# Writing out the remaining loops of a two-layer attention and experts kernel as straight text

## Chip, cores and metric

One core of one Trainium2 chip. The metric is the device time of one execution in microseconds, the median of several runs. Engines are called PE (TensorE matmuls; PEld its weight loads), DVE (VectorE), ACT (ScalarE), POOL (GpSimd) and SP (SyncE, which here only issues transfers); SPq is SP's queue of issues.

## What is computed

The input is x of 32 x 256 x 128 float32. The reference, cut to what matters:

```python
xn = layernorm(x)
x = x + attn0(xn) + ffn0(xn)
#   attn0: positions added, 16 heads of 8, softmax(QK^T) V, Wo, residual, layer norm
#   ffn0:  probs = softmax(xn @ Wg), 8 experts; each expert takes its 1024 best tokens
#          (top_k over all 8192); a token's output is weight * gelu(xn @ W1[e]) @ W2[e]
xn = layernorm(x)
x = x + attn1(xn) + ffn1(xn)
#   attn1: linear attention with random features (exp of projected q and k), 16 heads
#   ffn1:  two cycles of 6 routed and 2 shared gated experts, with RMS norm
```

## The kernel before

All data of a token stays in one core. The 8192 tokens lie as 64 tiles of 128 rows. The kernel has five blocks, one after the other, with a barrier of all engines between two of them. Inside a block every engine has its own instruction stream, written by hand, and the streams meet in semaphores: an instruction adds 1 (a DMA 16) when it is done, and another engine waits for a count. There is no scheduler; the order of the text is the order of the work. To let a loop run, waits inside it compare with a value worked out from the loop's index, and addresses that move with the index come from registers too.

1. `norm_block` (L157) normalises x in 8 chunks of 8 tiles, turns them and makes the router's logits. `over_chunks` (L146) runs on PE, DVE, ACT and POOL: first chunk, then a loop of 3 iterations of two chunks, then the rest. SP (L196) loads x in a loop of 3 iterations with two loads each, waiting for the load two before; behind the loop it loads the weights, 32 tiny pieces of biases (L207), and fills the experts' slots in DRAM with zeros (L214); it waits for these at L217.
2. `choice_block` (L316) finds each expert's threshold, the 1024th largest probability. The search fixes two bits of a float in each of 15 iterations (L393 on DVE, L482 on PE): DVE counts for three candidates (L398), PE sums the counts over the partitions (L484), DVE turns the sum into a digit (L402 to L406). Everything waits for the step before. The helper `Chain` puts a wait behind each step.
3. `attention_block` (L536) handles 32 batches of 256 tokens in a pipeline of periods (`over_periods`, L506). A period has 8 slots; in slot u each engine does its share for up to five batches at once: t (finish), b (scores and weighted values), r (row maxima), p and f (projections, split). Four periods stand in front of the loop, 14 iterations of two periods are in it (L516), four periods behind. SP's own loop (L769) has 15 iterations of two batches: it writes the split projections to DRAM, reads them back stacked and spreads the keys. The lines that the prediction names: L987 (PE turns the maxima), L830 (DVE folds them into the queries), L975 and L813 (PE makes score rows, DVE reduces them to maxima), L909 (ACT's exponentials), L996 and L1011 (scores, weighted values).
4. `expert_block` (L1088) runs the routed experts over 23 slot tiles of 512 tokens. `over_slot_tiles` (L1073): one tile in straight text, 10 iterations of two tiles (L1081), the rest in straight text. For each tile PE makes the hidden layer with three products (L134 to L136), turns the next tile (L1171) and multiplies the one before by w2 (L1188); ACT and DVE split into upper and lower parts (L1208, L1230 to L1236); DVE copies y (L1242). SP issues per tile the load of its rows (L1131), of w1 (L1135), of w2 (L1142) and the store of y (L1148); two of these need the tile's expert, which is read from SBUF into a register (L1126).
5. `second_block` (L1256), the second layer, is straight text already (`over_runs`, L1398, is a Python loop).

`carry_wait` (L124) is an empty semaphore step that holds a wait on its engine in front of the next instruction. The waits of the search, the pattern of all loops:

```python
with dve.Fori(0, STEPS) as i:
    own = Chain(dve, bits_own, i * 6)
    ...
    dve.wait_ge(summed, i + 1 + BASE)
    ...
    dve.wait_ge(bits_own, i * 6 + 6 + BASE)
```

Of the kernel before, what the change touches and what calls it, by code (L numbers as in the profile page):

```python
# [27 lines left out]
BATCH = 32  # L28
TILES = BATCH * SEQ // P
GROUP = 4  # L30
CHUNK = 8
# [47 lines left out]
def field(core, name):  # L79
    if name in COLUMN:  # L80
        at, width = COLUMN[name]
        return core.pack[:, at:at + width]
    at, width = COLUMN_0[name]
    return core.pack_0[:, at:at + width]
# [39 lines left out]
def carry_wait(core, eng):  # L124


    eng.sem_inc(core.passed, 1)
# [18 lines left out]
def over_chunks(eng, first, body, last):  # L146

    halves = TILES // CHUNK // 2
    first(Chunk(0, 0))
    with eng.Fori(0, halves - 1) as i:  # L150
        body(Chunk(i, 0), Chunk(i, 1))
        body(Chunk(i, 1), Chunk(i + 1, 0))
    body(Chunk(halves - 1, 0), Chunk(halves - 1, 1))
    last(Chunk(halves - 1, 1))


def norm_block(nc, core, x_dram, pack_dram, slots_in):  # L157

    with ExitStack() as ctx:
# [26 lines left out]
        @block.sync  # L186
        def _(sp):
            x_rows = x_dram.rearrange("(t p) d -> p t d", p=P)

            def load(c):  # L190
                sp.dma_start(core.x[:, tiles_of(c), :], x_rows[:, tiles_of(c), :]).then_inc(x_in[c.par], 16)

            sp.dma_start(core.pack[:, 0:FIRST], pack_dram[:, 0:FIRST]).then_inc(w_first, 16)
            load(Chunk(0, 0))
            load(Chunk(0, 1))
            with sp.Fori(0, TILES // CHUNK // 2 - 1) as i:  # L196
                for par in range(2):
                    sp.wait_ge(x_in[par], 16 * i + 16 + BASE)
                    carry_wait(core, sp)
                    load(Chunk(i + 1, par))  # L200
            sp.dma_start(core.pack_0[:, :], pack_dram[:, PACK:PACK + HELD_0]).then_inc(w_in, 16)
            sp.dma_start(core.pack[:, FIRST:PACK], pack_dram[:, FIRST:PACK]).then_inc(w_in, 16)
            for name, to in (("bq", core.bq), ("bk", core.bk)):
                for j in range(4):
                    for g in range(4):
                        at = PACK + COLUMN_0[name][0] + g
                        sp.dma_start(to[32 * j + g:32 * j + 32:4, :],  # L207
                                     pack_dram[32 * j:32 * j + HD, at:at + 1],
                                     allow_slow_non_contiguous=True).then_inc(b_in, 16)
            sp.wait_ge(zero_ready, 1 + BASE)  # L210
            fills = slots_in[0:SLOTS, :].rearrange("(p r) d -> p (r d)", p=P)
            for u in range(FILLS):
                to = slice(u * (SLOTS // FILLS), (u + 1) * (SLOTS // FILLS))
                sp.dma_start(fills[:, to], zero[:, :]).then_inc(filled, 16)  # L214
            sp.wait_ge(w_in, 32 + BASE)
            sp.wait_ge(b_in, 16 * 32 + BASE)
            sp.wait_ge(filled, 16 * FILLS + BASE)  # L217
# [98 lines left out]
def choice_block(nc, core):  # L316
# [6 lines left out]
    with ExitStack() as ctx:  # L323
# [42 lines left out]
        STEPS = VALUE_BITS // 2  # L366

        @block.vector
        def _(dve):
# [20 lines left out]
                c.step(dve.memset(bits_i[:, m:m + 1], (m + 1) << (VALUE_BITS - 2)))  # L390
            c.step(dve.memset(bit_f[:, :], float(1 << (VALUE_BITS - 2))))
            dve.wait_ge(vec, c.n + BASE)
            with dve.Fori(0, STEPS) as i:  # L393
                own = Chain(dve, bits_own, i * 6)
                own.link(dve.tensor_tensor(cand_i[:, :], best_i[:, :].broadcast_to([P, DIGITS]), bits_i[:, :],
                                           ALU.bitwise_or))
                for m in range(DIGITS):
                    dve.tensor_scalar(junk[:, m, :], pt[:, :], cand_i[:, m:m + 1].bitcast(F32), 0.0, ALU.is_ge, ALU.add,  # L398
                                      accum_out=count[:, m:m + 1]).then_inc(counted, 1)
                own.step(dve.tensor_scalar(bits_i[:, :], bits_i[:, :], 2, None, ALU.logical_shift_right))  # L400
                dve.wait_ge(summed, i + 1 + BASE)
                own.link(dve.tensor_scalar(over_cap[:, :], ps_n[:, 0:DIGITS], float(CAP), 0.0, ALU.is_ge, ALU.add,  # L402
                                           accum_out=digit[:, :]))
                own.link(dve.tensor_scalar(hit_i[:, :], digit[:, :], bit_f[:, 0:1], None, ALU.mult))
                own.step(dve.tensor_tensor(best_i[:, :], best_i[:, :], hit_i[:, :], ALU.bitwise_or))
                own.step(dve.tensor_scalar(bit_f[:, :], bit_f[:, :], 0.25, None, ALU.mult))  # L406
                dve.wait_ge(bits_own, i * 6 + 6 + BASE)
# [66 lines left out]
        @block.tensor  # L474
        def _(pe):
            same = field(core, "same_expert")
            pe.wait_ge(probs_ready, 1 + BASE)
            for q in range(4):
                last = pe.transpose(ps[:, q * P:(q + 1) * P],
                                    probs[:, 16 * q:16 * q + 16, :].rearrange("p t e -> p (t e)"), ident)  # L480
            last.then_inc(turned, 1)
            with pe.Fori(0, STEPS) as i:  # L482
                pe.wait_ge(counted, DIGITS * i + DIGITS + BASE)
                pe.matmul(ps_n[:, 0:DIGITS], same, count[:, :], start=True, stop=True).then_inc(summed, 1)  # L484
            pe.wait_ge(counted1, 1 + BASE)
            pe.matmul(ps_n[:, 0:1], same, count[:, 0:1], start=True, stop=True).then_inc(summed1, 1)
            pe.wait_ge(chosen, 1 + BASE)
            for m in range(2):
                last = pe.transpose(ps[:, m * P:(m + 1) * P], wide[:, m, :], ident)
            last.then_inc(back, 1)  # L490
            pe.wait_ge(tied_ready, 1 + BASE)
            pe.matmul(ps[:, :], field(core, "before"), flat(tied), start=True, stop=True)
            pe.matmul(ps_n[:, :], field(core, "ones"), flat(tied), start=True, stop=True).then_inc(ranked, 1)
            pe.wait_ge(picked, 1 + BASE)
            pe.matmul(ps[:, :], field(core, "before"), flat(work), start=True, stop=True)
            pe.matmul(ps_n[:, :], field(core, "ones"), flat(work), start=True, stop=True).then_inc(placed, 1)
# [9 lines left out]
def over_periods(eng, slot):  # L506


    def period(b, at=lambda n: Batch(n, n % 2, n // 2), steady=False):
        near = [at(b + d) if steady or 0 <= b + d < BATCH else None for d in (-1, 0, 1, 2, 3)]  # L510
        for u in range(8):
            slot(u, *near)

    for b in (-3, -2, -1, 0):
        period(b)
    with eng.Fori(0, (BATCH - 4) // 2) as i:  # L516
        for par in (1, 0):
            period(2 - par, lambda n: Batch(2 * i + n, n % 2, i + n // 2), steady=True)
    for b in range(BATCH - 3, BATCH + 1):
        period(b)  # L520
# [15 lines left out]
def attention_block(nc, core, slots_in, stack):  # L536
# [9 lines left out]
    with ExitStack() as ctx:  # L546
# [16 lines left out]
        halves = sb("a_halves", [P, 2, 2, SEQ], F32R)  # L563
# [156 lines left out]
        def _(sp):  # L720
# [27 lines left out]
            def prepare(n, par, first=False):  # L748
                write(n, 0)
                sp.wait_ge(qs_in, 48 * n + BASE)  # L750
                carry_wait(core, sp)
                write(n, 1)
                if not first:
                    spread(n - 1, 1 - par, 1)
                    sp.wait_ge(kz_in[0], 64 * n - 64 + BASE)
                    carry_wait(core, sp)
                    sp.wait_ge(kz_in[1], 64 * n - 64 + BASE)
                    carry_wait(core, sp)
                read(n, 0, ks[:, par], (0, 1, 0), ks_in)
                sp.wait_ge(qm_ready, 2 * n - 2 + BASE)  # L760
                carry_wait(core, sp)
                read(n, 1, qs[:, par], (0, 0, 1), qs_in)
                sp.wait_ge(ks_in, 48 * n + 48 + BASE)
                carry_wait(core, sp)
                spread(n, par, 0)

            prepare(0, 0, first=True)
            prepare(1, 1)
            with sp.Fori(0, BATCH // 2 - 1) as i:  # L769
                for par in range(2):  # L770
                    prepare(2 * i + 2 + par, par)
            spread(BATCH - 1, 1, 1)
# [300 lines left out]
def over_slot_tiles(eng, slot):  # L1073


    def around(c, at=lambda n: SlotTile(n, n % 2, n // 2), steady=False):
        slot(*[at(c + d) if steady or 0 <= c + d < SLOT_TILES else None for d in (-1, 0, 1, 2)])

    around(0)
    pairs = (SLOT_TILES - 3) // 2  # L1080
    with eng.Fori(0, pairs) as i:  # L1081
        for u in (1, 2):
            around(u, lambda n: SlotTile(2 * i + n, n % 2, i + n // 2), steady=True)
    for c in range(2 * pairs + 1, SLOT_TILES + 1):
        around(c)
# [1135 lines left out]
```

## Time and profile before

| | us |
|---|---|
| median of 3 runs | 2103.97 (2103.58 to 2104.86) |
| the profiled execution | 2104.69 |
| its span, first to last instruction | 2102.4 |

Granted TensorE clock over the span: 0.963 of full speed. The profile is of one execution. Its rows give, for an instruction or a run of them, the start in us from the span's start, the time in us, the engine, the line and the operation with output and input tiles; what stands in brackets is idle time of that engine just before, and what ended it. Register, branch and semaphore instructions run in the engines' sequencers and have no row.

### The profile page before, as it was taken

What the parts mean: (1) busy time and instruction counts of PE and PEld (TensorE: products, weight loads), DVE (VectorE), ACT (ScalarE), POOL (GpSimd) and SP (SyncE); (2) the same over time, 40 slices, a digit from 0 to 9 for tenths busy, and PEclk for the clock granted to TensorE, in tenths of its full rate; (3) what the DMA queues carried; (4) which work ended last, traced back from release to release, by engine and by line L of the source; (5) the groups of instructions that cost most, each with busy time, mean ns of one, the idle gap of its engine ahead of it and who ended that gap; (6) DMA issues with size and microseconds to landing.
All of it is one profiled execution on the core that took longest, in us unless ns stands there. A gap on an engine that the chain in (4) does not pass through costs nothing.

```text
span 2102.4 us, 42854 instructions
## 1 busy us (share of the span) xinstructions
PE 1788.6 (85%) x12976; PEld 1329.1 (63%) x12976; DVE 1759.3 (84%) x3794; ACT 1155.3 (55%) x1854; POOL 572.8 (27%) x803
## 2 busy tenths in 40 slices
PE   7121999999999996893999999999999999899997
PEld 6110565556555564673777777877777777677775
DVE  6565788888888884342999999999999999999997
ACT  3000455555555554340766676766767666767675
POOL 3002244544454444003113031221221211312210
PEclk9985899999999998896999999999999999999999
DMA  6101333333333330562233333333333323333322
GB/s 230 42 0 42 105 108 109 100 101 102 111 103 98 105 108 14 152 175 55 82 93 90 95 95 95 100 92 92 86 102 85 107 80 98 87 96 87 101 83 69
DMA packets 162663, 198.38 MB, mean 94 GB/s; under 512 B 18704, under 2 KB 105712, under 8 KB 162272
## 3 DMA queue, kind: packets, MB, share of 16 engines
q1 hardware_dynamic: 158368, 188.17, 30.8%
q0 software_dynamic: 4160, 8.53, 1.6%
q8 instruction: 71, 1.16, 0.2%
q14 instruction: 64, 0.52, 0.1%
HBM read 125.15 MB, written 54.53 MB: 85 GB/s over the span
## 4 chain that ended last, share of the span: by engine, by line
DVE 21%; PE 18%; issue 7%; ACT 4%; DMA 3%; POOL 1%; SPq 0%; DVEq 0%; POOLq 0%; ACTq 0%
PE s_ps_d L2029 6%; DVE s_gh L1659 5%; DVE s_gh L1669 4%; DVE s_h L1674 3%; PE s_ps_c L1943 2%; DMA s_rows<-kq_dram 2%; DVE s_fmax L1694 2%; PE s_ps_u L134 1%; ACT s_h L1811 1%; DMA kq_dram<-s_kq_hi 1%; PE s_ps_u L136 1%; PE s_ps_u L135 1%; PE s_ps_n L1975 1%; DVE s_h L1665 1%; PE s_ps_c L1934 1%
## 5 line engine op out<-in xcount | busy, mean ns | idle before, releaser
L813 DVE TENSOR_REDUCE a_mx<-a_ps_a 128x2 f32<-128x512 f32 x512 | 328.2, 682 | 74.1 <-PE a_ps_a L975 70.3
L909 ACT ACTIVATE a_ex<-a_ps_s 128x1024 f32<-128x1024 f32 x256 | 262.0, 1024 | 185.3 <-PE a_ps_s L996 182.2
L2029 PEld LDWEIGHTS s_ps_d<-pack,s_h 128*128 128x128 f32 x2048 | 255.5, 191 | 99.3 <-DVE s_h L1674 56.0
L2029 PE MATMUL s_ps_d<-pack,s_h 128*128 128x128 f32 x2048 | 281.4, 280 | 36.3 <-DVE s_h L1674 21.4
L1811 ACT ACTIVATE s_h<-s_ps_u,s_half_ub 128x512 f32<-128x512 f32 x256 | 176.1, 688 | 175.7 <-PE s_ps_u L136 175.1
L1816 ACT ACTIVATE s_th<-s_ps_g,s_half_b 128x512 f32<-128x512 f32 x256 | 175.1, 684 | 69.7 <-PE s_ps_g L136 43.6
L975 PE MATMUL a_ps_a<-a_kz,a_qs 128*128 128x512 f32 x512 | 186.8, 430 | 23.0 <-DMA a_kz<-a_ks 12.6
L996 PE MATMUL a_ps_s<-a_qm,a_kz 128*128 128x256 f32 x1024 | 191.6, 309 | 0.0
L1659 DVE SCALAR_TENSOR_TENSOR s_gh<-s_ps_g,s_gate_b,s_h 128x512 f32<-128x512 f32 x256 | 190.2, 743 | 1.3 <-ACT s_h L1811 1.2
L1011 PE MATMUL a_ps_o<-a_ex,a_vs 128*32 128x256 f32 x2048 | 163.6, 391 | 3.4 <-ACT a_ex L909 1.3
L1694 DVE TENSOR_REDUCE s_fmax<-s_ps_c 128x16 f32<-128x1024 f32 x128 | 155.3, 1213 | 9.4 <-PE s_ps_c L1943 9.4
L1696 DVE TENSOR_TENSOR s_feat<-s_ps_c,s_fmax 128x1024 f32<-128x1024 f32 x128 | 156.7, 1224 | 4.4
L996 PEld LDWEIGHTS a_ps_s<-a_qm,a_kz 128*128 128x128 f32 x1024 | 142.9, 190 | 18.8 <-issue 15.6
L1669 DVE SCALAR_TENSOR_TENSOR s_gh<-s_th,s_gh 128x512 f32<-128x512 f32 x192 | 142.2, 740 | 6.5
L1674 DVE TENSOR_TENSOR s_h<-s_gh,s_wide_w 128x512 f32<-128x512 f32 x192 | 132.8, 692 | 6.5
L1822 ACT ACTIVATE s_feat<-s_feat 128x1024 f32<-128x1024 f32 x128 | 134.4, 1050 | 0.0
L975 PEld LDWEIGHTS a_ps_a<-a_kz,a_qs 128*128 128x128 f32 x512 | 89.6, 192 | 56.3 <-ACT a_full L903 18.9
L134 PE MATMUL s_ps_g<-s_x_hi,s_gate_hi 128*128 128x512 f32 x256 | 122.4, 478 | 3.0 <-DVE s_gh L1659 2.9
L134 PE MATMUL s_ps_u<-s_x_hi,s_up_hi 128*128 128x512 f32 x256 | 123.0, 481 | 0.0
L1943 PE MATMUL s_ps_c<-s_stack_p,s_rows 128*128 128x256 f32 x512 | 94.4, 307 | 21.0 <-DMA s_rows<-kq_dram 13.2
L1518 POOL TENSOR_TENSOR s_res<-x,pack 128x512 f32<-128x512 f32 x16 | 17.6, 1102 | 314.1 <-DVE s_fmax L1694 314.1
L136 PE MATMUL s_ps_u<-s_x_lo,s_up_hi 128*128 128x512 f32 x256 | 101.6, 397 | 0.0
(325 smaller groups left out, 3795.0 us busy)
## 6 DMA issues: line engine op xcount, KB each, us to landing
s_wide_w<-wide_dram SPq DMA_DIRECT2D x192, 256.0 KB, 3.5
s_rows<-kq_dram SPq DMA_DIRECT2D x96, 256.0 KB, 4.1
stack<-a_halves SPq DMA_DIRECT2D x64, 256.0 KB, 2.0
a_kz<-a_ks SPq DMA_DIRECT2D x256, 64.0 KB, 2.1
a_ks<-stack SPq DMA_DIRECT2D x96, 128.0 KB, 2.8
a_qs<-stack SPq DMA_DIRECT2D x96, 128.0 KB, 2.6
kq_dram<-s_kq_hi SPq DMA_DIRECT2D x32, 256.0 KB, 3.7
kq_dram<-s_kq_lo SPq DMA_DIRECT2D x32, 256.0 KB, 3.8
```

The lines of the kernel that those rows point to most:

```text
L134: pe.matmul(out, lh, rh, start=start, stop=False)
L813: dve.tensor_reduce(mx[:, r.par, t, 4 * g + 2 * jp:4 * g + 2 * jp + 2], ps_a[place % 2][:, :].rearrange("p (h k) -> p h k", h=2), AX.X, AL ...
L909: act.activation(ex[:, u % 2], ps_s[u % 2][:, :].rearrange("p (j q) -> p j q", j=4), ACT.Exp).then_inc(exped, 1)
L975: pe.matmul(ps[:, :], qs[:, r.par, g, t * P:(t + 1) * P], kz[:, r.par, g, 2 * jp:2 * jp + 2, :], start=True, stop=True).then_inc(rows_made, 1)
L996: last = pe.matmul(ps_s[u % 2][:, j * SEQ:(j + 1) * SEQ], kz[:, b.par, g, j, kt * P:(kt + 1) * P], qm[:, g, :], start=True, stop=True)
L1659: dve.scalar_tensor_tensor(gh[:, x % 2], ps_g[x % 2][:, :], gate_b[:, x:x + 1], h[:, x % 2], ALU.add, ALU.mult).then_inc(gh_ready, 1)
L1669: dve.scalar_tensor_tensor(gh[:, x % 2], th[:, x % 2], 1.0, gh[:, x % 2], ALU.add, ALU.mult).then_inc(full_ready, 1)
L1674: dve.tensor_tensor(h2[:, x % 2], gh[:, x % 2], wide_w[:, e % WIDE, :], ALU.mult).then_inc(h2_ready, 1)
L1694: dve.tensor_reduce(fmax[:, i % 2, :], ps, AX.X, ALU.max).then_inc(f_own, 1)
L1811: act.activation(h[:, x % 2], ps_u[:, :], ACT.Identity, bias=half_ub[:, x:x + 1], scale=0.5).then_inc(h_ready, 1)
L1816: act.activation(th[:, x % 2], ps_g[x % 2][:, :], ACT.Tanh, bias=half_b[:, x:x + 1], scale=0.5).then_inc(th_ready, 1)
L2029: last = pe.matmul(ps_d[:, tiles(t)], h2[:, x % 2, tiles(t)], step(x)[4], start=x == 0 and t == 0, stop=x == STEPS - 1 and t == GROUP - 1, ...
```

## The change

Every `eng.Fori(...)`, a loop that runs on the chip, becomes a Python `range`, so that the body is emitted once for each value of the index, with constants in place of the registers. Six places:

```diff
 def over_chunks(eng, first, body, last):
-    with eng.Fori(0, halves - 1) as i:
+    for i in range(halves - 1):
         body(Chunk(i, 0), Chunk(i, 1))
         body(Chunk(i, 1), Chunk(i + 1, 0))
...
-            with sp.Fori(0, TILES // CHUNK // 2 - 1) as i:
+            for i in range(TILES // CHUNK // 2 - 1):
                 for par in range(2):
                     sp.wait_ge(x_in[par], 16 * i + 16 + BASE)
...
-            with dve.Fori(0, STEPS) as i:
+            for i in range(STEPS):
                 own = Chain(dve, bits_own, i * 6)
...
-            with pe.Fori(0, STEPS) as i:
+            for i in range(STEPS):
                 pe.wait_ge(counted, DIGITS * i + DIGITS + BASE)
...
-    with eng.Fori(0, (BATCH - 4) // 2) as i:
+    for i in range((BATCH - 4) // 2):
         for par in (1, 0):
             period(2 - par, lambda n: Batch(2 * i + n, n % 2, i + n // 2), steady=True)
...
-            with sp.Fori(0, BATCH // 2 - 1) as i:
+            for i in range(BATCH // 2 - 1):
                 for par in range(2):
                     prepare(2 * i + 2 + par, par)
...
-    with eng.Fori(0, pairs) as i:
+    for i in range(pairs):
         for u in (1, 2):
             around(u, lambda n: SlotTile(2 * i + n, n % 2, i + n // 2), steady=True)
```

The operations, their order, the buffers and the transfers stay. In the experts' tiles the expert's number, and with it the address of its weights, still comes from a register.

## Rows read from the trace of the kernel before

**Rows 1.** The page, part 1: busy us, share of the span, instructions.
```profile
PE 1788.6 (85%) x12976; PEld 1329.1 (63%) x12976; DVE 1759.3 (84%) x3794; ACT 1155.3 (55%) x1854; POOL 572.8 (27%) x803
```

**Rows 2.** Windows: stretch, its us, busy us (xcount) of PE, PEld, DVE, ACT, POOL; clock, DMA.
```profile
225.00:832.00 607.00, 574.47 (x4506) 357.79 (x4505) 502.19 (x1122) 337.38 (x410) 280.48 (x436) 0.99 0.33 98
832.00:955.00 123.00, 93.86 (x598) 79.12 (x598) 47.12 (x94) 42.20 (x70) 2.20 (x4) 0.90 0.54 147
955.00:2102.00 1147.00, 1039.32 (x7594) 830.05 (x7594) 1068.42 (x2062) 748.27 (x1315) 255.74 (x294) 0.98 0.32 89
```

**Rows 3.** Timeline, end of the norm, SP's queue and ACT.
```profile
42.43 8.47 SPq L214 DMA_DIRECT2D slots_in<-n_zero  x8
...
56.48 0.22 ACT L277 ACTIVATE probs<-n_ps_l 128x64 f32<-128x64 f32 x1 [3.19 <-PE n_ps_l L302]
```

**Rows 4.** Waits of SP's queue: in total, times, longest.
```profile
SPq L217 <- DMA slots_in<-n_zero: 9.3, 1, 9.3
```

**Rows 5.** Timeline of DVE in the search: entry, one back edge, exit.
```profile
69.16 0.16 DVE L395 TENSOR_TENSOR c_cand_i<-c_best_i,c_bits_i 128x3 int32<-128x3 int32 x1 [0.26 <-DVE c_bit_f L391]
...
84.78 0.15 DVE L406 TENSOR_SCALAR c_bit_f<-c_bit_f 128x1 f32<-128x1 f32 x1
85.32 0.16 DVE L395 TENSOR_TENSOR c_cand_i<-c_best_i,c_bits_i 128x3 int32<-128x3 int32 x1 [0.39 <-DVE c_bit_f L406]
85.51 0.75 DVE L398 TENSOR_SCALAR_CACHE_REDUCE c_junk<-c_pt,c_cand_i 128x512 f32<-128x512 f32 x1
...
129.44 0.74 DVE L409 TENSOR_SCALAR_CACHE_REDUCE c_junk<-c_pt,c_best_i 128x512 f32<-128x512 f32 x1 [0.22 <-DVE c_bit_f L406]
```

**Rows 6.** Windows, attention: from one batch's first exponential (L909) to the next batch's.
```profile
283.49:302.55 19.06, 18.14 (x144) 11.33 (x143) 16.19 (x37) 10.63 (x14) 8.98 (x15) 1.00 0.34 103
302.55:321.49 18.94, 18.12 (x144) 11.32 (x143) 16.14 (x37) 10.64 (x14) 8.99 (x15) 1.00 0.35 104
```

**Rows 7.** Timeline, attention: the same steps inside the loop and behind it.
```profile
757.31 0.66 PE L987 MATMUL a_ps_o<-pack,a_mrow 128*128 128x128 f32 x4
...
758.09 0.69 DVE L830 TENSOR_TENSOR a_qm<-a_ps_o,a_qs 128x512 fp32r<-128x512 f32 x1
...
776.25 0.66 PE L987 MATMUL a_ps_o<-pack,a_mrow 128*128 128x128 f32 x4
...
776.95 0.69 DVE L830 TENSOR_TENSOR a_qm<-a_ps_o,a_qs 128x512 fp32r<-128x512 f32 x1
```

**Rows 8.** Timeline, experts: SP's issues in straight text (845) and in the loop; PE.
```profile
845.37 0.35 SPq L1142 DMA_DIRECT2D e_w<-pack_dram  x1
845.83 0.59 SPq L1131 DMA_DIRECT2D e_xs<-slots_in  x1
...
884.02 0.49 PE L134 MATMUL e_ps_h<-e_x_hi,e_w_hi 128*128 128x512 f32 x1
...
887.87 0.49 PE L134 MATMUL e_ps_h<-e_x_hi,e_w_hi 128*128 128x512 f32 x1
...
890.41 0.34 SPq L1142 DMA_DIRECT2D e_w<-pack_dram  x1
891.37 0.39 SPq L1131 DMA_DIRECT2D e_xs<-slots_in  x1
...
892.80 0.49 PE L134 MATMUL e_ps_h<-e_x_hi,e_w_hi 128*128 128x512 f32 x1
...
895.23 0.34 SPq L1142 DMA_DIRECT2D e_w<-pack_dram  x1
895.92 0.38 SPq L1131 DMA_DIRECT2D e_xs<-slots_in  x1
...
899.05 0.65 PE L1171 MATMUL e_ps_t<-pack,e_xs 128*128 128x128 f32 x4 [0.79 <-DMA e_xs<-slots_in]
```

**Rows 9.** The page's DMA queues, and a window of the last stage.
```profile
q8 instruction: 71, 1.16, 0.2%
...
1204.40:1237.27 32.87, 31.73 (x236) 25.73 (x236) 31.76 (x59) 23.13 (x42) 9.64 (x10) 1.00 0.36 98
```

## The prediction

> **What bounds the kernel now.** I read the page first. PE is busy for 85% of the span and DVE for 84% [rows 1], so no engine alone is the bound and neither share says what a shorter instruction stream is worth. I then cut the span into stages with the windows view [rows 2]. The last stage, from 955 us on, takes 1147 of 2102 us and holds no loop; the change does not touch it. The loops sit in the norm, the search, the attention (607 us) and the experts' tiles (123 us with their prologue). What a loop costs in each has to be read from the wait that ends last there.
>
> In the **norm** ScalarE's last move starts at 56.48 us, while the SyncE queue still issues fills of the slots until 50.90 us (42.43 + 8.47) [rows 3] and then waits 9.3 us for them to land [rows 4]. So SyncE's queue ends this stage, not the engines that compute.
>
> In the **search** everything is one chain through DVE and a short matmul. Within an iteration a step follows the end of the one it waits for within 0.03 us (L395 ends at 85.48, the next count starts at 85.51), but at the back edge DVE stands idle for 0.39 us between L406 and the next L395 [rows 5].
>
> In the **attention** two batches make one iteration. The batch behind the back edge takes 19.06 us, the one in the middle of the body 18.94 [rows 6]. DVE is busy for 16.2 of these and PE for 18.1: the path changes between the two and ScalarE.
>
> In the **experts** two tiles make one iteration, and PE starts on a tile's product 3.85 us after the one before, then 4.93 us after (884.02, 887.87, 892.80); the longer one holds an idle time that ends with the landing of the next rows [rows 8]. Those loads are issued by SyncE, which issues four transfers a tile one after another.
>
> **The change, part by part.** Every back edge, every loop counter, and the arithmetic that makes wait values and addresses go away. No operation, transfer, buffer or order changes. The profile does not count register and branch instructions, so I price them by comparing the same pair of instructions in a loop and in straight text of this trace.
>
> *Search.* There are 15 iterations, so 14 back edges. I take the gap that a plain chained step has, at most 0.04 us, as what is left: 0.39 - 0.04 = 0.35 us, times 14 = 4.9 us. Leaving the loop costs 0.22 us before L409 and entering it 0.26 us before the first L395 [rows 5], of which 0.18 and 0.22 go. Sum 5.3 us, all on the path, as nothing runs beside it. The bounds are narrow: 4.7 if the chained wait keeps some of it, 5.6. The Trainium skill, in "Advanced Engine Details and Errata", section Control Flow Timing, gives a compare-and-branch as about 108 ns; by that figure alone the 14 edges would be an estimated 1.5 us. The trace has 0.39 us for the edge with what surrounds it, and I go by the trace.
>
> *Norm.* Three iterations on each engine. Their edges on PE, DVE, ScalarE and GpSimd are covered by SyncE's queue, which ends 3.5 us after them (50.90 + 9.3 against 56.7) [rows 3, 4]. If that cover were gone, three edges at 0.35 us on one engine would be 1 us. On SyncE itself the loads of x wait for data, so much of an earlier issue is given back; what remains is the address arithmetic between the last wait and its load, and the exit. Nearest row: in the experts a load behind a back edge starts 0.62 us after the transfer before it, in straight text 0.11 us [rows 8]. So one edge is 0.5 us. I take 0.7 us, with 0 and 1.5 (three edges) as ends.
>
> *Attention.* Two comparisons. A fold (L830) that waits for PE's turned maxima starts 0.78 us after those matmuls in the loop (757.31 to 758.09) and 0.70 us in the straight periods behind it (776.25 to 776.95) [rows 7]: where a wait's value is computed just ahead of it, the wake-up costs some 0.08 us more. This fold stands once a batch at a place where DVE is the one behind: 28 x 0.08 = 2.2 us. The back-edge batch is 0.12 us longer than its neighbour [rows 6]; 14 x 0.12 = 1.7 us, of which a part is the same stall, so 1.2. Sum 3.4 us. The low end is 0.5, if other work takes up these gaps, and not below nothing, as no queue gets an instruction more; the high end is 10: eight slots a batch, each with a wake-up of 0.08 us on the path, give 0.64 us a batch and 18 us, but PE's and DVE's busy times leave most of those hops covered, and I take some four and a half of eight. GpSimd and ScalarE lose register work too; both stand idle for long here (9.0 and 10.6 of 19 us busy) [rows 6], so it is costed at nothing. What hides it is that idle time.
>
> *Experts.* SyncE's L1142 to L1131 leaves 0.11 us between the two transfers in straight text (845.72 to 845.83), 0.35 us in mid-body (895.57 to 895.92) and 0.62 us across the back edge (890.75 to 891.37) [rows 8]. Per pair of tiles that is 0.24 + 0.51 us, and the smaller indices before the stores come on top. The rows of a tile are taken by PE 3.13 us after their load is issued (895.92 to 899.05). So each load moves forward by a quarter to half a microsecond, and PE's idle time of 0.79 us a pair [rows 8] shrinks. Low end: 0.23 us a pair, one of the two. High end: both slots fall to 3.85 us, 8.78 - 7.70 = 1.08 us a pair (8.78 is 884.02 to 892.80). When SyncE gets faster it will next wait for DVE's copy of y, and w1 of the tile, issued behind its rows, can be the last to come. So I take 0.6 us, between the ends: ten pairs, 6.0 us (2.3 to 10.8).
>
> *Added.* Code has to be fetched that was held before: the loops' bodies repeat, straight text does not. The page has 71 packets, 1.16 MB, on one instruction queue, so 16 KB each [rows 9]. The last stage has 7594 matmuls and 7594 weight loads [rows 2]; over 71 packets that is about 210 instructions a packet. The attention's 4506 + 4505 would be some 40 more packets for PE. Its cover is the prefetch, and the last stage shows it: a window of 32.87 us there with code fetched all along has PE at 31.7 and DVE at 31.8 us busy [rows 9]. I cost it at nothing; the second rival has its price.
>
> **Sum**: 5.3 + 0.7 + 3.4 + 6.0 = 15.4 us. The profiled execution took 2104.69 us (span 2102.4 and 2.3 around it), 0.7 us above the median of the runs, 2103.97. 2104.69 - 15.4 = 2089.3, and less the 0.7 us, 2088.6. I forecast **2088.5 us**.
>
> **Rivals.** *Only the chains count* (20%). The search's edges go, but in the attention the freed time is taken up by the path's next wait, and in the experts SyncE just waits for y instead of computing. Then 5.3 + 0.3 + 0.5 + 2.3 = 8.4 us: 2095.5. For it: PE is busy 18.1 of 19 us. Against it: the 0.12 us between neighbours shows that at least the edge is on the path.
> *Code fetches come to stand on the path* (6%, slower). Place: PE in the attention, 40 packets. If each one held PE by 1 us, the loss would be 40 us and the time 2104 - 15 + 40 = 2129. It decides from 15.4 / 40 = 0.39 us a packet on. It could also act through the transfers, where a packet sits in front of a transfer that PE waits for. Against it: the last stage fetches at a like rate and its windows are full [rows 9]. The Trainium skill, in "Runtime: NRT & Kernel Launch", section Instruction fetch mechanics, has the sequencer fetch the next block while the current one runs, the crossing mostly hidden; the trace agrees, with PE at 31.73 of 32.87 us.
> *Everything is given back* (14%, faster still). The experts fall to PE's own 3.85 us (10.8), the attention gives 7, the norm 1.2, the search 5.3: 24.3 us, 2079.7.
> *The change does nothing* (4%), if wait values were already folded into constants or the gains were met by equal losses of transfers late in the last stage: 2104. The 0.39 us speaks against the first.
> My forecast has 56%.
>
> **Numbers.** The bounds of the terms together reach from 4.7 + 0 + 0.5 + 2.3 = 7.5 us to 5.6 + 1.5 + 10 + 10.8 = 27.9 us less, 2096.5 to 2076. The rivals on the faster side lie in it. The range is 2078 to 2097, which leaves the last 2 us of the joint low end and the slower and unchanged cases out. A measurement of this kernel tells a difference from about 0.2% on, 4.2 us, from none. Faster takes the forecast and both faster cases: 0.90. Within 0.2%: 0.04. Slower: 0.06.
>
> **What would show it.** Right, if in the new profile: DVE's gap before L395 is at or under 0.05 us and iterations follow each other in 3.67 instead of 4.02 us (129.44 - 69.16 over 15); SyncE's fills end about 0.7 us sooner; neighbouring batches are equal and near 18.85 us; the experts' pairs take some 8.0 us with SyncE waiting on y; the last stage keeps its 1147 us within 2. Wrong, if the instruction queues show far more packets and PE has idle times that no semaphore ends, if the attention's batches stay at 19.0 us on average, or if the last stage has shifted by more than the loops gave.

## The result and the profile after

The changed kernel takes **2088.69 us** (median of 4 runs, 2087.96 to 2090.21) against 2103.77 us of the kernel before beside it (2102.08 to 2104.86). The ratio is 0.9931, with a 95% interval of 0.9919 to 0.9944: 15.1 us less. The profiled execution took 2089.19 us, with a span of 2087.4.

The page of the changed kernel, engines and instruction queues, against [rows 1, 9]:

```profile
PE 1786.8 (86%) x12976; PEld 1328.4 (64%) x12976; DVE 1764.1 (85%) x3794; ACT 1157.3 (55%) x1854; POOL 573.5 (27%) x803
...
q8 instruction: 106, 1.74, 0.4%
q14 instruction: 95, 0.78, 0.1%
```

The counted work is the same; 35 packets of 16 KB more came in on one instruction queue, and 31 of 8 KB on the other (64 before).

**Search.** Timeline of DVE, one former back edge and the exit, against [rows 5]:

```profile
82.30 0.15 DVE L406 TENSOR_SCALAR c_bit_f<-c_bit_f 128x1 f32<-128x1 f32 x1
82.48 0.16 DVE L395 TENSOR_TENSOR c_cand_i<-c_best_i,c_bits_i 128x3 int32<-128x3 int32 x1
82.68 0.75 DVE L398 TENSOR_SCALAR_CACHE_REDUCE c_junk<-c_pt,c_cand_i 128x512 f32<-128x512 f32 x1
...
122.94 0.75 DVE L409 TENSOR_SCALAR_CACHE_REDUCE c_junk<-c_pt,c_best_i 128x512 f32<-128x512 f32 x1
```

L406 ends at 82.45 and L395 starts at 82.48: 0.03 us where 0.39 stood. From the first L395 (67.78) to L409 it is 55.16 us instead of 60.28, 3.68 an iteration instead of 4.02.

**Norm.** SP's fills on the timeline, then SP's wait for them, against [rows 3, 4]:

```profile
41.96 8.30 SPq L214 DMA_DIRECT2D slots_in<-n_zero  x8
```
```profile
SPq L217 <- DMA slots_in<-n_zero: 8.4, 1, 8.4
```

The fills' issue ends at 50.26 us, 0.64 sooner, and they land 0.9 us faster. ScalarE's last move is not sooner (56.59, before 56.48). DVE's first step of the search (L379) starts at 61.52 instead of 62.73.

**Attention.** Windows of two neighbouring batches (columns as in [rows 2]), against [rows 6]; then the timeline of the fold, against [rows 7]:

```profile
239.19:258.05 18.86, 18.14 (x143) 11.31 (x142) 16.26 (x37) 10.72 (x13) 6.36 (x12) 1.00 0.33 97
258.05:276.90 18.85, 18.13 (x143) 11.34 (x142) 16.26 (x37) 10.72 (x13) 9.01 (x15) 1.00 0.35 104
```
```profile
744.25 0.20 DVE L824 SCALAR_TENSOR_TENSOR a_mrow<-a_mx,a_mx_hi 128x32 f32<-128x32 f32 x1
...
744.51 0.66 PE L987 MATMUL a_ps_o<-pack,a_mrow 128*128 128x128 f32 x4 [0.48 <-DVE a_mrow L824]
...
747.33 0.66 PE L987 MATMUL a_ps_o<-pack,a_mrow 128*128 128x128 f32 x4
748.02 0.69 DVE L830 TENSOR_TENSOR a_qm<-a_ps_o,a_qs 128x512 fp32r<-128x512 f32 x1
```

Neighbours are equal (one batch of the 28 full ones takes 19.12 us, the others 18.83 to 18.87). The fold L830 starts 0.69 us after L987 instead of 0.78. From the first exponential of the first batch to that of the last it is 580.84 us (221.73 to 802.57), before 584.73 (227.94 to 812.67): 3.9 us less.

**Behind the last batch** 1.1 us are lost. Windows from the last batch's first exponential to the end of the attention (L691), of the kernel before, then of the changed one:

```profile
812.67:834.45 21.78, 13.16 (x120) 7.69 (x118) 5.93 (x23) 9.74 (x12) 12.32 (x19) 0.87 0.04 13
```
```profile
802.57:825.48 22.91, 14.32 (x120) 8.49 (x118) 5.94 (x23) 9.75 (x12) 12.26 (x18) 0.80 0.04 13
```

The same 120 matmuls keep PE busy 1.16 us longer at a mean clock of 0.80 instead of 0.87. In the changed kernel the granted clock fell from 2.4 to 1.2 GHz 13.5 us behind the first of these times, in the kernel before 16.3 us behind it, PE having idled between its last short groups; the matmuls that follow are the attention's last.

**Experts.** Timeline of PE's transposes and SP's issues over one short and one long tile, against [rows 8]:

```profile
858.89 0.34 SPq L1142 DMA_DIRECT2D e_w<-pack_dram  x1
859.34 0.38 SPq L1131 DMA_DIRECT2D e_xs<-slots_in  x1
...
861.95 0.66 PE L1171 MATMUL e_ps_t<-pack,e_xs 128*128 128x128 f32 x4
...
862.65 0.60 ACT L1208 ACTIVATE e_x_hi<-e_ps_t 128x512 fp32r<-128x512 f32 x1
863.00 0.39 SPq L1131 DMA_DIRECT2D e_xs<-slots_in  x1
...
866.88 0.66 PE L1171 MATMUL e_ps_t<-pack,e_xs 128*128 128x128 f32 x4 [1.02 <-DMA e_xs<-slots_in]
...
867.57 0.60 ACT L1208 ACTIVATE e_x_hi<-e_ps_t 128x512 fp32r<-128x512 f32 x1 [1.08 <-PE e_ps_t L1171]
```

The issue gap from L1142 to L1131 is 0.11 us, as the prediction had it for straight text. The rows issued at 859.34 are taken 2.6 us later, those issued at 863.00 only 3.9 us later, and PE idles 1.02 us for them. The view of the transfers for 863 to 867 us, with one queue's packets, MB and share of 16 engines, says what else was under way:

```profile
q8 instruction: 1, 0.02, 1.5%
```

One code packet of 16 KB, which took 0.96 us from 863.80 on. The load of the rows raises its semaphore in 16 single steps as its parts land. For the load issued at 863.00 fifteen of them came between 865.41 and 865.77 us and the last at 866.83, 1.06 us behind; for the load of 859.34, with no packet near it, the last came 0.02 us behind the fifteenth. From the first to the last conversion L1208 the stage takes 92.36 us, before 96.68: most tiles 3.7 to 4.1 us, where 3.9 and 4.8 took turns, but behind the first four there are five of 4.4 to 5.5.

**Last stage.** Window from 4.08 us behind the start of the experts' last copy of y, as in [rows 2]:

```profile
941.76:2087.38 1145.62, 1039.34 (x7594) 829.50 (x7594) 1069.16 (x2062) 748.27 (x1315) 256.26 (x294) 0.98 0.31 90
```

1145.6 us against 1147.0, with no line of it changed.

### The profile page after: what moved, and what is told of

It reads as the page before. It is cut to its first block, busy times and chain, and to the rows that moved or that the text cites. A ratio compares the mean times of both kernels' runs of the same rounds, so it can differ in the third digit from the quotient of the medians.

```text
span 2087.4 us, 39277 instructions
## 1 busy us (share of the span) xinstructions
PE 1786.8 (86%) x12976; PEld 1328.4 (64%) x12976; DVE 1764.1 (85%) x3794; ACT 1157.3 (55%) x1854; POOL 573.5 (27%) x803
## 4 chain that ended last, share of the span: by engine, by line
DVE 22%; PE 20%; issue 6%; ACT 4%; DMA 2%; POOL 1%; SPq 0%; DVEq 0%; POOLq 0%; ACTq 0%
PE s_ps_d L2029 6%; DVE s_gh L1659 5%; DVE s_gh L1669 4%; DVE s_h L1674 3%; PE s_ps_c L1943 2%; ACT s_h L1811 1%; DVE s_fmax L1694 1%; PE s_ps_u L134 1%; PE s_ps_u L136 1%; PE s_ps_u L135 1%; DVE s_h L1665 1%; PE s_ps_n L1975 1%; PE s_ps_c L1934 1%; DMA s_rows<-kq_dram 1%; DVE s_acc L1679 1%
## 5 line engine op out<-in xcount | busy, mean ns | idle before, releaser
L909 ACT ACTIVATE a_ex<-a_ps_s 128x1024 f32<-128x1024 f32 x256 | 262.4, 1025 | 184.9 <-PE a_ps_s L996 180.9
L1659 DVE SCALAR_TENSOR_TENSOR s_gh<-s_ps_g,s_gate_b,s_h 128x512 f32<-128x512 f32 x256 | 190.3, 743 | 1.3 <-ACT s_h L1811 1.2
L975 PEld LDWEIGHTS a_ps_a<-a_kz,a_qs 128*128 128x128 f32 x512 | 89.7, 193 | 53.3 <-ACT a_full L903 14.7
L1943 PE MATMUL s_ps_c<-s_stack_p,s_rows 128*128 128x256 f32 x512 | 94.0, 306 | 18.5 <-DMA s_rows<-kq_dram 8.9
```

The costliest lines, as they stand in the source:

```text
L909: act.activation(ex[:, u % 2], ps_s[u % 2][:, :].rearrange("p (j q) -> p j q", j=4), ACT.Exp).then_inc(exped, 1)
L975: pe.matmul(ps[:, :], qs[:, r.par, g, t * P:(t + 1) * P], kz[:, r.par, g, 2 * jp:2 * jp + 2, :], start=True, stop=True).then_inc(rows_made, 1)
L1659: dve.scalar_tensor_tensor(gh[:, x % 2], ps_g[x % 2][:, :], gate_b[:, x:x + 1], h[:, x % 2], ALU.add, ALU.mult).then_inc(gh_ready, 1)
```

## The experiments

All kernels were written with one helper that chooses, for each stage and engine, between the loop and straight text:

```diff
-    with eng.Fori(0, pairs) as i:
+    for i in each(eng, pairs, "experts", name):
...
+def each(eng, n, stage, name):
+    if stage + "." + name in STRAIGHT:
+        yield from range(n)
+    else:
+        with eng.Fori(0, n) as i:
+            yield i
```

So each edit below is the line STRAIGHT (none listed is the kernel before, all listed the changed one). Ratios are against the kernel before on the same chip, whose medians were 2101.4 (s1 to s4), 2101.4 (s5 to s8) and 2102.0 us (s9 to s12).

**One stage alone.**

```diff
+STRAIGHT = "norm.* search.*"
```


> Only the norm's and the search's loops are written out; attention and experts keep theirs. In the changed kernel the attention's first exponential came 6.2 us sooner (227.94 to 221.73). Theory (each stage's gain is its own and adds up): first exponential at 221.7 within 0.2, search iterations 3.67 us apart, all behind it as in the kernel before; time 6.2 us less, about 2097.6. Rival (a gain is taken back further on, or part of the 6.2 came from elsewhere): time less by under 4 us.

Measured: 2095.52 us, ratio 0.9976 (0.9966 to 0.9987). First exponential at 221.20, 6.7 us sooner; the search 55.14 us. The attention kept its 584.65.

```diff
+STRAIGHT = "attention.*"
```


> Only the attention's loops are written out, on all engines and the transfer queue. Theory: batches of 18.85 us each instead of 19.06 and 18.94, so 3.9 us between the first exponential of the first and of the last batch; with it the clock falls or does not fall early in the attention's tail (1.1 us there by chance). Time 2100 (2099 to 2101). Rival (what the attention gained in the changed kernel hangs on the other stages' straight text): under 2 us or over 5.

Measured: 2101.44 us, ratio 0.9998 (0.9989 to 1.0007): **no gain in the time**, and so a miss: 3.9 us less were expected. The stage itself did as expected, 581.13 us, 3.6 less. What took it back in the profiled execution is read from two windows, the experts' first four tiles here and in s1, whose text for them is the same:

```profile
844.45:864.85 20.40, 16.39 (x75) 13.73 (x76) 6.55 (x13) 8.39 (x14) 0.00 (x0) 0.69 0.43 119
```
```profile
839.71:857.13 17.42, 13.58 (x75) 11.29 (x76) 6.61 (x14) 8.31 (x13) 0.00 (x0) 0.85 0.52 141
```

3.0 us between two executions of the same 75 matmuls, at a mean clock of 0.69 and 0.85. In s2 PE's clock was back at 2.4 GHz 12.8 us behind the first conversion, in s1 5.3 us, before 10.1. Against the kernel before, s2 lost 0.7 us ahead of the first exponential, 1.1 behind the last batch (22.91 for 21.78), 1.3 in these four tiles (20.40 for 19.08) and 0.6 in the rest of them: 3.7 us, as much as the attention gave. The profiled execution is the slowest of the eleven (2103.92), so it shows more loss than the median has. The granted clocks of the single runs say something of the others: in s2 3 of 11 had a mean over 0.97, of the kernel before 15 of 23. Those over 0.97 have medians of 2100.0 and 2101.2 us, the rest 2102.1 and 2102.5. So a lower clock took part of the gain, but at like clock only 0.4 to 1.2 us of the 3.6 are seen; where the rest went is open.

```diff
+STRAIGHT = "experts.*"
```


> Only the experts' tiles are written out, on all engines. In the changed kernel the first to the last conversion L1208 took 92.36 us instead of 96.68: most tiles 3.7 to 4.1 us, but four of 4.4 to 5.5 where a 16 KB code packet of PE fell. Theory: the packets of 16 KB lie elsewhere now (less code is ahead of them) but there are again three to five of them between the first and the last tile, each with a tile longer than 4.4 us on it; the stretch takes 91.5 to 93.5 us and the time is 4 us less (2099 to 2101). Rival (the long tiles are fixed places of the work, as the memory's or an expert's change): the same tiles are long as in the changed kernel, whatever the packets do.

Measured: 2096.06 us, ratio 0.9972 (0.9963 to 0.9982): 5.3 us less, where 4 (2099 to 2101) were expected. The stage took 92.03 us, inside the expected. Packets of 16 KB at 876.74, 900.93, 917.77 and 934.39 us lie in the tiles that begin at 875.91 (4.67 us), 900.13 (4.64), 917.30 (4.61) and 933.36 (4.84); one at 858.98 did no harm, and one tile of 4.82 (908.44) has only a packet of 8 KB in it (909.32). Counted from the first conversion these are the 8th, 14th, 18th and 22nd interval; in the changed kernel the packets of 16 KB lie in the 7th, 11th, 15th and 21st. Only the 18th is long in both (4.48 us there, with a packet of 8 KB at 909.12).

**Which engine in the experts.** From here on the stage is read from the fifth to the last conversion L1208, where the clock is full in every execution. The kernel before has 77.60 us there, the changed one, window of that stretch:

```profile
855.11:929.71 74.60, 67.89 (x471) 58.75 (x470) 37.81 (x74) 31.60 (x54) 0.00 (x0) 1.00 0.70 190
```

```diff
+STRAIGHT = "norm.* search.* attention.* experts.sp experts.act experts.dve"
```


> The changed kernel, but PE keeps its loop over the experts' tiles; all other engines are straight there. Theory (code packets of 16 KB for PE stand in front of the rows' transfers): no such packet between the first and the last tile but at the ends, no tile of over 4.4 us in the loop, first to last L1208 in 88 to 90 us instead of 92.4, and 2 to 4 us less than the changed kernel in that stage, time about 2086. Rival A (PE's own edges and counters were what the loop cost): a tile behind each edge longer by 0.3 us or more, the stretch 92 to 95 us. Rival B (packets cost nothing, long tiles come from elsewhere): the four long tiles stay, 92 to 93 us.

Measured: 2086.01 us, ratio 0.9929 (0.9915 to 0.9942). The stretch:

```profile
855.33:926.45 71.12, 68.87 (x470) 59.15 (x469) 36.64 (x72) 31.73 (x54) 0.00 (x0) 1.00 0.73 198
```

No 16 KB packet was in it. One tile was over 4.4 us (4.59), where none was expected; a packet of 8 KB came 0.09 us ahead of the issue of its rows. The transfers' view counts, from 850 to 925 us, four such packets in the changed kernel and none here. Rows issued at 875.35 were taken at 878.07, after 2.7 us. PE's own edges and counters cost nothing that can be seen there. Both rivals fall.

```diff
+STRAIGHT = "norm.* search.* attention.* experts.pe experts.act experts.dve"
```


> The changed kernel, but the transfer queue (SyncE) keeps its loop over the experts' tiles. I read the stage from the fifth to the last conversion L1208, behind the clock's rise: 77.6 us before, 74.6 changed, 71.1 with PE's loop kept. Theory (the gain there is SyncE issuing the rows sooner, the loss PE's code packets): the gain goes, the packets stay, 77 to 80 us, pairs of tiles at 8.5 to 9.5. Rival (the other engines' edges and counters were the gain): 75 us or less.

Measured: 2090.68 us, ratio 0.9952 (0.9937 to 0.9967). The stretch:

```profile
852.78:930.80 78.02, 69.55 (x470) 58.58 (x469) 36.40 (x72) 32.15 (x54) 0.00 (x0) 1.00 0.66 182
```

With SyncE in its loop nothing of the gain is left, though PE, DVE and ScalarE are straight.

```diff
+STRAIGHT = "norm.* search.* attention.* experts.sp"
```


> The changed kernel, but in the experts only SyncE is written out; PE, VectorE and ScalarE keep their loops. Theory (the whole gain there is SyncE's, and every code packet less helps): fifth to last conversion 70 to 71.5 us, no tile over 4.4 us, time 1 to 4 us under the changed kernel on the same chip. Rival (VectorE's or ScalarE's hops and edges matter once SyncE is quick): 72 to 75 us, no better than the changed kernel.

Measured: 2087.37 us, ratio 0.9929 (0.9915 to 0.9942). The stretch:

```profile
852.74:924.46 71.72, 69.60 (x469) 59.67 (x469) 36.60 (x72) 31.80 (x54) 0.00 (x0) 1.00 0.72 196
```

Just over the expected 71.5 and under the rival's 72, with one tile of 4.58 us: within 0.6 us of s4's 71.12, SyncE alone gives the stage's gain. The time is 0.75 us under the changed kernel's on the same chip (next run), less than the 1 to 4 expected and not to be told from none.

**Are the packets the cause?** One run moved them:

```diff
+            [carry_wait(core, pe) for _ in range(128)]
             over_chunks(pe, turn, body, logits)
```


> The changed kernel with 128 semaphore increments more on PE ahead of the norm's first transposes, where PE waits for x, so that the borders of its 16 KB code packets fall at other instructions. In the changed kernel the packets in the experts lay 26.5, 42.8, 59.7 and 84.3 us behind the first conversion L1208, each in a tile of 4.4 to 5.5 us. Theory (packets make the long tiles): packets 6 to 12 us earlier and the long tiles with them; stage from the fifth to the last conversion 73.5 to 75 us as before. Rival (the long tiles are fixed in the work): the same tiles stay long.

Measured: 2094.15 us, ratio 0.9968 (0.9956 to 0.9980); the added increments delayed the first exponential by 7.3 us against the changed kernel, so the time says nothing here. The packets came 18.5, 34.9, 51.7 and 75.7 us behind the first conversion, 8 us earlier. The stretch took 72.80 us, a little under the 73.5 to 75 expected. Timeline of a tile that had been short (lines are one higher), and the transfers' view from 878.5 to 882.2 us:

```profile
877.97 0.60 ACT L1209 ACTIVATE e_x_hi<-e_ps_t 128x512 fp32r<-128x512 f32 x1
878.52 0.38 SPq L1132 DMA_DIRECT2D e_xs<-slots_in  x1
882.18 0.66 PE L1172 MATMUL e_ps_t<-pack,e_xs 128*128 128x128 f32 x4 [1.08 <-DMA e_xs<-slots_in]
```
```profile
q8 instruction: 1, 0.02, 1.5%
```

Counted from the first conversion, this is the ninth interval, 4.91 us (4.23 in the changed kernel). Those with a 16 KB packet in the changed kernel, the seventh (4.92), eleventh (5.49), fifteenth (4.44) and twenty-first (5.01), are 4.10, 4.80, 4.10 and 4.03 now; the one that stayed long holds a packet of 8 KB (887.45). The four 16 KB packets lie in the fifth, ninth, thirteenth and nineteenth, of 4.21, 4.91, 4.42 and 4.08 us. So the long tiles moved with the packets, and not every packet hits a transfer that PE waits for. The landings say how. In the changed kernel the last of the 16 parts of the rows' load came 1.06, 0.78 and 1.45 us behind the fifteenth in the seventh, fifteenth and twenty-first interval, in s12 (the next run) 0.80, 0.79 and 0.50, in s8's ninth 0.79 (in its fifth 0.86, but PE idled only 0.38 us for it); in s4 and s11, which have no 16 KB packet there, it was at most 0.18 us for every load of the stage. The eleventh interval is another case and stands in the last section. Packets of 8 KB take part too: the eighteenth interval of the changed kernel, s4 and s11 (4.48, 4.59, 4.58 us) has one that starts 0.1 us ahead of the issue of the rows; in s12 it starts 0.22 us behind that issue, and the interval takes 3.84.

The changed kernel, unaltered, a second time:

> The changed kernel once more, beside the run above on the same chip, for the comparison of the two. Theory: 15 us (14 to 16) under the kernel before, fifth to last conversion 73.5 to 75 us with long tiles where PE's code packets fall. Rival (what I read of the long tiles was one execution's accident): no long tile there, 71 us.

Measured: 2088.12 us, ratio 0.9932 (0.9918 to 0.9945). Long intervals again at the seventh (4.58), eleventh (5.38), fifteenth (4.35) and twenty-first (4.33), each with a 16 KB packet that started 0.5 to 0.95 us into it. The stretch was a little under the expected:

```profile
854.55:927.46 72.91, 68.26 (x471) 58.64 (x470) 36.99 (x73) 31.62 (x54) 0.00 (x0) 1.00 0.71 194
```

**Which engine in the attention.** The expectations of s6, s7, s9 and s10 count from ScalarE's table load at L909 to the last exponential before the last batch (221.39 to 809.85 before, 588.5 us). The time from that load to the first exponential varies (6.55 us before, 5.42 in s10), which I had not seen when I wrote them. The measure kept here is first exponential to first exponential: 584.73 before, 580.84 changed.

```diff
+STRAIGHT = "attention.dve"
```


> The kernel before, with the attention written out on VectorE alone. Theory (the step of the prediction: VectorE's fold L830 stands on the path once a batch): the last of the eight slots between exponentials falls from 2.89 to 2.82 us, the fifth stays at 2.43, the stage from the first batch's to the last batch's exponential goes from 588.5 to 586.3 (0.07 a batch). Rival A: the whole gain is VectorE's, 584.6. Rival B: none of it, 588 or more.

Measured: 2099.04 us, ratio 0.9992 (0.9983 to 1.0001). The stage is 582.93, 1.8 us less (586.7 by the other measure). The fold on the timeline:

```profile
755.35 0.66 PE L987 MATMUL a_ps_o<-pack,a_mrow 128*128 128x128 f32 x4
756.04 0.69 DVE L830 TENSOR_TENSOR a_qm<-a_ps_o,a_qs 128x512 fp32r<-128x512 f32 x1
```

0.69 us after L987, as in the changed kernel: DVE's straight text alone does that. But the slot that I had named for it kept 2.89 us; the batch became shorter in its second slot (3.22 for 3.34 behind the edge and 3.23 in its neighbour). Window of a batch that stood behind the back edge and took 19.06 us:

```profile
245.62:264.53 18.91, 18.11 (x144) 11.30 (x143) 16.31 (x37) 10.62 (x13) 6.37 (x12) 1.00 0.32 96
```

Its neighbour takes 18.92, before 18.94. The hop became shorter as expected, but the stage's gain is nearly all in the batches behind the edge.

```diff
+STRAIGHT = "norm.* search.* attention.sp attention.act attention.dve attention.pool experts.sp experts.act experts.dve"
```


> The changed kernel, but PE keeps its loops in the attention and in the experts. Theory (PE's registers cost nothing there, since other engines or its own full queue hide them): first exponential of the first to that of the last batch 584.4 to 585 us, fifth to last conversion 71 us, time 2085 to 2087. Rival (PE's edge stands on the attention's path; it was busy 18.1 of 19 us): alternating batches return, 586 us or more, time 2088 or more.

Measured: 2084.82 us, ratio 0.9929 (0.9916 to 0.9943). The attention takes 582.56 us, 1.7 more than with PE straight: the rival holds for the attention (586.3 by its own measure), though neighbouring batches do not alternate (18.91 and 18.92) and the time did not reach its 2088. The fifth to the last conversion took 71.08 us. The page counts 72 packets on q8 here, 106 in the changed kernel: this queue carries PE's code.

```diff
+STRAIGHT = "norm.sp attention.pe attention.dve"
```


> The kernel before with straight text on PE and VectorE in the attention, and on the transfer queue alone in the norm. So far, first to last batch's first exponential: 588.5 with loops, 586.7 with VectorE straight, 586.3 with all but PE, 584.5 with all. Theory (the period of a batch runs through PE and VectorE, each giving 1.9 us; ScalarE, GpSimd and SyncE give nothing): 584.4 to 585.2 us. Rival (PE's part needs ScalarE's, whose slots of 2.89 and 2.43 us shrank only when it was straight): 586 or more. Norm: theory (SyncE's queue ends the stage) first L395 at 67.9 to 68.3 us, the loop's entry of 0.2 staying; rival (another engine) 69 or later.

Measured: 2097.86 us, ratio 0.9979 (0.9970 to 0.9988). The attention takes 580.83 us, the whole gain (584.25 by the other measure, a little under the expected). First L395 at 68.14 us, as expected for SyncE's queue alone; its wait for the fills:

```profile
SPq L217 <- DMA slots_in<-n_zero: 9.5, 1, 9.5
```

The timeline of PE's hop, DVE's L824 to PE's L987:

```profile
749.17 0.20 DVE L824 SCALAR_TENSOR_TENSOR a_mrow<-a_mx,a_mx_hi 128x32 f32<-128x32 f32 x1
...
749.43 0.65 PE L987 MATMUL a_ps_o<-pack,a_mrow 128*128 128x128 f32 x4 [0.39 <-DVE a_mrow L824]
```

L824 ends at 749.37 and L987 starts 0.06 us later.

```diff
+STRAIGHT = "norm.pe norm.act norm.dve norm.pool attention.sp attention.act attention.pool"
```


> The complement: in the attention ScalarE, GpSimd and SyncE straight, PE and VectorE with loops; in the norm all but the transfer queue straight. Theory: attention 588 to 588.5 us as with all loops, first L395 at 68.9 to 69.6 as before. Rival (ScalarE's hops are on the path): attention 587 us or less.

Measured: 2101.69 us, ratio 0.9997 (0.9988 to 1.0006). The attention takes 584.71 us, as with all loops (587.3 by the measure that the load spoils, between the theory and the rival). The same hop here:

```profile
751.74 0.20 DVE L824 SCALAR_TENSOR_TENSOR a_mrow<-a_mx,a_mx_hi 128x32 f32<-128x32 f32 x1
...
752.06 0.65 PE L987 MATMUL a_ps_o<-pack,a_mrow 128*128 128x128 f32 x4 [0.56 <-DVE a_mrow L824]
...
754.88 0.66 PE L987 MATMUL a_ps_o<-pack,a_mrow 128*128 128x128 f32 x4
755.66 0.69 DVE L830 TENSOR_TENSOR a_qm<-a_ps_o,a_qs 128x512 fp32r<-128x512 f32 x1
```

0.12 us in PE's hop (751.94 to 752.06) and 0.78 in DVE's. ScalarE, GpSimd and SyncE give nothing in the attention. In the norm, though, the first L395 came at 67.77 us with only the *other* engines straight, against 68.95 to 69.61 in the four kernels profiled with the norm's loops and 66.86 to 67.83 with all straight: this expectation failed. SyncE's wait for the fills:

```profile
SPq L217 <- DMA slots_in<-n_zero: 7.8, 1, 7.8
```

## Why the prediction was right, and where not

**The sum.** 15.4 us were forecast and 15.1 came by the medians (15.5 by the profiled executions, 15.05 by their spans). Of the 15.05 us the four terms gave 14.7. The stretches without a loop, forecast at nothing, gave 0.3: 1.2 in the last stage and 0.7 ahead of it, less 1.3 between the last batch's first exponential and the experts' first conversion and 0.3 between search and attention. The experts gave 1.7 us less than forecast, norm and attention 1.0 more. That these errors nearly cancel is luck, and the closeness of the number is no proof of its terms.

**Search**, 5.3 forecast: 5.12 us between the first L395 and L409 and 0.16 at the entry. The term holds; the former edge was taken at no more than 0.04 us and has 0.03. The Trainium skill, "Advanced Engine Details and Errata", section Control Flow Timing, has a compare-and-branch at about 108 ns; an edge with its counter and wait values cost 0.36 us here (0.39 less 0.03), so the measurement decides.

**Norm**, 0.7 forecast: 1.2 us, inside the 0 to 1.5. SyncE's queue does end the stage: in every execution but s8's, where PE was delayed, L379 starts 2.56 to 2.85 us after the fills have landed. That only its own straight text would pay failed: s9 (SyncE alone) and s10 (all but SyncE) gained 1.1 and 1.4 us against the loops' mean of 69.2, all together some 1.7. The end of the fills' issue came 0.63 us sooner in the changed kernel, near the term. The other 0.9 us is the wait behind it: 7.8 to 8.4 us in the eight executions with the other four engines straight and undelayed, 9.3 to 9.6 in the five with their loops. So those engines' text reaches this stage through the landing of the fills; how, no run shows. 0.3 us is given back, as L379 starts 2.85 instead of 2.56 us after the landing. The executions of one text differ by up to 1 us at the first L395, so the shares stay open.

**Attention**, 3.4 forecast: 3.9 us between the first and last batches' exponentials. The mechanism was right in part: an engine whose wait value is computed in a register woke up later, by 0.06 us on PE (L824 to L987) and 0.09 on VectorE (L987 to L830). But the parts of the sum were mis-sized. It had VectorE's hop, in every batch, at 2.2 us and the back edge at 1.2. With VectorE alone straight (s7) the batch behind the edge fell by 0.15 us and its neighbour by 0.02: 14 of each make 2.1 and 0.3 us, of which two longer batches (19.17 and 19.20) took some 0.6 back, leaving the 1.8 measured. So the alternation was VectorE's back edge, and its hop hardly paid, though it became shorter itself. PE's hop, for which the sum had no term, gave 2.1 (582.93 to 580.83), with batches of 18.85 in place of 18.91. That the term came near is luck. Unforeseen was the 1.1 us of the clock behind the last batch.

**Experts**, 6.0 forecast: 4.3 us from the first to the last conversion, of which 1.3 lie in the first four tiles, where the clock plays in, and 3.0 behind them. The changed kernel's pairs take 8.29 us on average there (74.60 over nine) where some 8.0 were foretold. The step on SyncE's issue was right in kind and near in size: with PE's code out of the way, the stretch of nine pairs fell by 6.5 us (77.60 to 71.12), 0.72 a pair for 0.6. Without SyncE nothing fell. As foretold, SyncE then waits for y: 25.0 us in 21 waits, before 17.4 in 13. **The step that failed is "Added", code fetch costed at nothing.** Over the attention and the last stage it holds, but for the one batch of 19.12 us, whose cause is not shown; 31 more packets of 16 KB came in the attention (37 for 6), where some 40 were foretold. In the experts the price was 3.5 us in the profiled execution and 1.8 in s12 (74.60 and 72.91 less s4's 71.12), for four packets 0.4 to 0.9 us each: a part of the rows' load lands late, and PE waits for it. The prediction had named this way for it in its second rival ("where a packet sits in front of a transfer that PE waits for"), but put the place in the attention. The windows of the last stage that were its evidence have other covers: there PE is full, in the experts it waits for the rows. The Trainium skill, "Runtime: NRT & Kernel Launch", section Instruction fetch mechanics, has the crossing mostly hidden; the trace agrees for PE's own stream (each full batch of the attention has one or two packets of 16 KB, and all but one take 18.83 to 18.87 us) and not for the rows' transfers beside it.

**Last stage**, within 2 us forecast: 1101.74 to 1100.56 from its first L1659 to the end. All fourteen profiled executions, with the same text there, lie between 1099.3 and 1101.7.

**Where the gain went in s2** is read for one execution only. The separate stages' medians add up to 5.9 - 0.1 + 5.3 = 11.1 us against 13.9 for all at once on the third chip; each is uncertain by some 2 us, so whether the stages are worth more together stays open.

**A better version?** s4, s6 and s11 come out at 0.9929 of the kernel before, the changed one at 0.9931 and 0.9932. The stage from the fifth conversion on is 1.2 to 3.5 us shorter in the profile with PE's loop kept, but the intervals of the times overlap wholly: no gain over the changed kernel is shown.

## What to carry to other kernels

A loop costs where an engine's back edge or its wake-up is on the chain, so count both for each engine in one period, PE's too, and look at the issue gaps of the transfer queue first where rows are loaded just in time: there one queue in straight text gave the gain of the stage. Code fetches cost little here where the engines are full, but each is a transfer that can hold up a part of a load that something waits for; leave the engine with the most instructions in its loop where its loop costs nothing. A stage that gains need not show in the time: s2's did not.

## What the runs showed of the hardware

The granted clock moved stages whose text was the same by about as much as parts of this change gave: the attention's last stretch by 1.2 us, the experts' first four tiles by 3.0 (s1 and s2). It fell to 1.2 GHz 13.3 to 17.5 us behind the last batch's first exponential, and the attention's last stretch took 22.9 us where it fell early and 21.7 where it fell late. The window of s5, where it fell latest, has the same text as the changed kernel's above:

```profile
802.49:824.22 21.73, 13.10 (x120) 7.70 (x118) 5.93 (x23) 9.74 (x12) 12.28 (x19) 0.90 0.04 13
```

And it came back 4.4 to 12.8 us behind the experts' first conversion; their first four tiles took 16.6 to 20.4 us, with loops or without.

Two code packets side by side came with a long issue: in the changed kernel's eleventh interval SP's issue of L1131 took 1.25 us instead of 0.38, with packets of 8 and 16 KB at 880.03 and 880.12, and PE idled 1.70 us for the rows. In s12 the same pair came at the same place and the issue took 1.23 us; in s11, with the packet of 8 KB alone just ahead of it, 0.38. The changed kernel:

```profile
880.21 1.25 SPq L1131 DMA_DIRECT2D e_xs<-slots_in  x1
...
883.95 0.66 PE L1171 MATMUL e_ps_t<-pack,e_xs 128*128 128x128 f32 x4 [1.70 <-DMA e_xs<-slots_in]
```
